# Normalisation, epsilon, the maxima's split, the small rotation's sum and the constant rows move to GpSimd

## What was changed

Five pieces of work move, the estimated times in `work()` and the dependences in `needs()` move with them, and the tables in `LEAD` hold other numbers, so the planned order differs everywhere. `xn_ready` now counts two per unit. `nmx` has two buffers. The output bias is prepared once as a full 128 x 128 tile and added to x by GpSimd between the normalisation and the unit's residual addition.

```diff
     steps = norm_steps(None)
+    if kind in CONSTANT:
+        steps.insert(1, ("bias",))
...
-        "st": [("dve", 1.29), ("pool", 0.64)],
-        "xn": [("dve", 0.64)],
+        "st": [("dve", 1.0), ("pool", 0.85)],
+        "xn": [("pool", 0.8)],
+        "bias": [("pool", 0.75)],
-        "rope": [("dve", 0.8 if low else 1.94)],
+        "rope": [("dve", 0.8)] if low else [("dve", 1.3), ("pool", 1.25)],
-        "stack": [("sp", 3.2)],
+        "stack": [("sp", 7.6)],
-        "parts": [("dve", 0.83)],
+        "parts": [("pool", 1.0)],
-        "out": [("pe", 4.38 if big else 1.26 if low else 0.45), ("dve", 1.63), ("pool", 0.64)],
+        "out": [("pe", 3.7 if big else 0.5), ("dve", 1.35), ("pool", 0.85)],
...
-PER_UNIT = 0.0005
+PER_UNIT = 0.01
...
                 def root(u, ahead):
-                    pool.wait_ge(var_ready, VAR_NO[u, ahead] + 1)
+                    pool.wait_ge(var_ready, 2 * (VAR_NO[u, ahead] + 1))
+                    link(nc.gpsimd.tensor_tensor(var_eps[:, b], mean_var[:, b, :, 1], eps[:], ALU.add))
                     nc.gpsimd.tensor_tensor(rstd[:, b], var_eps[:, b], minus_half[:], ALU.pow).then_inc(rstd_ready, 1)
...
+                def norm(u, ahead):
+                    b = UNITS[u][1]
+                    xn = xn_ffn if ahead else xn_attn
+                    if ahead and u == BATCH:
+                        pool.wait_ge(pv_done, gbase[BATCH - RING + 1])
+                    elif ahead and qbase[u]:
+                        pool.wait_ge(xq_scaled, qbase[u])
+                    elif u > BATCH * ahead:
+                        pool.wait_ge(front_full, FRONT_NO[u - 1, ("xT", ahead)] + 1)
+                    pool.wait_ge(rstd_ready, RSTD_NO[u, ahead] + 1)
+                    for t in range(TILES):
+                        nc.gpsimd.tensor_scalar(xn[:, t, :], x[:, b, t, :], mean_var[:, b, t, 0:1],
+                                                rstd[:, b, t:t + 1], ALU.subtract, ALU.mult).then_inc(xn_ready, 1)
+
+                def negated_maxima(u):
+                    ...
+                    if u:
+                        pool.wait_ge(back_full, BACK_NO[u - 1, ("nm",)] + 1)
+                    src, rest = nmx[:, u % 2], nmx_d[:]
+                    p1, p2, p3 = (nm3[:, :, :, i * HEADS:(i + 1) * HEADS] for i in range(3))
+                    link(nc.gpsimd.tensor_copy(p1, twice(src)))
+                    link(nc.gpsimd.tensor_tensor(rest, src, p1[:, :, 0, :], ALU.subtract))
+                    link(nc.gpsimd.tensor_copy(p2, twice(rest)))
+                    nc.gpsimd.tensor_tensor(p3, twice(rest), p2, ALU.subtract).then_inc(nm_ready, 1)
...
+                    if step == ("rope",) and kind != "lowrank":
+                        pool.wait_ge(rope_ready, 2 * (sbase[u] + 1))
+                        nc.gpsimd.tensor_tensor(small_r, small_r, small_d[:], ALU.add).then_inc(rot_ready, 1)
+                    if step == ("bias",):
+                        pool.wait_ge(xn_ready, 2 * (XN_NO[u, False] + 1))
+                        nc.gpsimd.tensor_tensor(x[:, b], x[:, b], const[kind][:].unsqueeze(1).to_broadcast([P, TILES, DIM]),
+                                                ALU.add).then_inc(const_added, 1)
...
                 def stats(b):
-                        link(nc.vector.bn_stats(stats6[:, t, :], x[:, b, t, :]))
+                        nc.vector.bn_stats(stats6[:, t, :], x[:, b, t, :]).then_inc(dve_link, 1)
+                    dve.wait_ge(dve_link, linked[0])
-                        link(nc.vector.bn_aggr(mean_var[:, b, t, :], stats6[:, t, :]))
-                    nc.vector.tensor_scalar(var_eps[:, b], mean_var[:, b, :, 1], EPS, None, ALU.add).then_inc(var_ready, 1)
+                        nc.vector.bn_aggr(mean_var[:, b, t, :], stats6[:, t, :]).then_inc(var_ready, 1)
...
-                            nc.vector.tensor_tensor(small_r, small_r, sin_part, ALU.add).then_inc(rot_ready, 1)
...
-                        three_parts(nm3, nmx[:], nmx_d[:], nm_ready)
...
-                            if has_const:
-                                last = mm(o, ones[:], const_row[kind][:], False, True)
```

More of the change, by code:

```diff
@@ L47 @@
 SMALL = ("causal", "chunk", "lowrank")
+CONSTANT = ("band", "lowrank")
 UNITS = [(kind, b) for kind in (*ATTENTIONS, "end") for b in range(BATCH)]
@@ L124, in work @@
         "down": [("pe", 1.34)],
-        "res": [("dve", 0.34), ("sp", 0.1)] if kind == "end" else [("dve", 1.63), ("pool", 0.64)],
+        "res": [("dve", 0.34), ("sp", 0.5)] if kind == "end" else [("dve", 1.35), ("pool", 0.85)],
         "qk": [("pe", 1.43), ("dve", 1.56), ("pool", 1.21)] if big else [("pe", 0.72 if low else 1.43)],
-        "rope": [("dve", 0.8 if low else 1.94)],
+        "rope": [("dve", 0.8)] if low else [("dve", 1.3), ("pool", 1.25)],
         "cast": [("act", 0.52)] if big else [("act", 0.52), ("pool", 1.1)],
@@ L154, in needs @@
         if name == "xT":
-            yield (u, ("xq", 1), "pool") if step[1] and AHEAD[kind] == "ffn1" else (u, ("xn", step[1]), "dve")
+            yield u, ("xq", 1) if step[1] and AHEAD[kind] == "ffn1" else ("xn", step[1]), "pool"
         if name == "ffn" and step[1] < 3:
@@ L168, in needs @@
         if name == "nm":
-            yield u, ("parts",), "dve"
+            yield u, ("parts",), "pool"
         if name == "S" and step[1] == 0:
@@ L190, in needs @@
     if eng == "dve":
[L191 to L196, removed]
+        if step == ("xq", 0):
+            yield u, ("xn", True), "pool"
         if step == ("xq", 0) and same:
@@ L218, in needs @@
                 yield u - 1, ("cast", 1), "pool"
-        if name == "parts" and u:
-            yield u - 1, ("nm",), "pe"
+        if step == ("score", 0) and u >= 2:
+            yield u - 2, ("parts",), "pool"
+        if name == "out" and kind in CONSTANT:
+            yield u, ("bias",), "pool"
     if eng == "act":
@@ L228, in needs @@
         elif step == ("cast", 0):
-            yield u, ("rope",), "dve"
+            yield u, ("rope",), "dve" if kind == "lowrank" else "pool"
             if u > BATCH:
@@ L242, in needs @@
     if eng == "pool":
+        if name == "xn":
+            yield (u - BATCH, ("out",), "pool") if step[1] else (u, ("st",) if kind == "band" else ("res",), "pool")
+            if step[1] and u == BATCH:
+                yield BATCH - RING, LAST_V["band"], "pe"
+            elif u > BATCH * step[1]:
+                yield (u - 1, ("xq", 0), "dve") if step[1] and same and AHEAD[kind] == "ffn1" else (u - 1, ("xT", step[1]), "pe")
+        if name == "parts":
+            yield u, ("score", SCORE_FILLS[kind] - 1), "dve"
+            if u:
+                yield u - 1, ("nm",), "pe"
         if step == ("xq", 1):
@@ L276 @@
     "pe": {
[L277 to L282, removed]
+        "tail": {"band": -1.574, "causal": 26.104, "chunk": 10.753, "lowrank": -0.884},
@@ L283 @@
+        "finish": {"causal": -2.336, "chunk": -0.206, "lowrank": -0.262, "end": -0.693},
+        "forward": {"causal": 9.636, "chunk": -0.478, "lowrank": 0.173, "end": -1.16},
+        "operands": {"band": 4.447, "causal": 7.702, "chunk": 18.901, "lowrank": 57.299},
+        "maxima": {"band": 15.183, "causal": -0.256, "chunk": 0.135, "lowrank": -1.548},
+        "back": {"band": -2.437, "causal": -0.43, "chunk": -0.634, "lowrank": -1.541},
     },
     "act": {
-        "tail": {"band": 10.476, "causal": 17.966, "chunk": 26.744, "lowrank": 30.64},
@@ L286 @@
[L286 to L289, removed]
+        "tail": {"band": 53.895, "causal": 17.872, "chunk": 17.73, "lowrank": 16.182},
+        "finish": {"lowrank": -10.956, "end": -33.98},
+        "forward": {"causal": -0.537, "chunk": 17.288, "lowrank": 1.988, "end": 21.987},
@@ L290 @@
+        "operands": {"band": -1.911, "causal": -2.563, "chunk": -3.605, "lowrank": 4.31},
+        "back": {"band": 0.035, "causal": -3.733, "chunk": 11.32, "lowrank": 7.631},
     },
     "dve": {
[L292 to L295, removed]
@@ L296 @@
-        "maxima": {"band": -46.374, "causal": 26.385, "chunk": 0.005, "lowrank": 0.278},
+        "tail": {"band": 24.321, "causal": 37.26, "chunk": 2.316, "lowrank": -0.51},
+        "finish": {"causal": -16.196, "chunk": -16.754, "lowrank": -16.243, "end": -0.226},
+        "forward": {"causal": 0.613, "chunk": 33.846, "lowrank": 11.755, "end": -4.652},
+        "operands": {"band": 33.419, "causal": -10.053, "chunk": 2.99, "lowrank": 16.104},
+        "maxima": {"band": 32.94, "causal": 14.633, "chunk": 16.275, "lowrank": 22.45},
@@ L297 @@
     },
     "pool": {
[L299 to L302, removed]
+        "tail": {"band": 8.427, "causal": 6.479, "chunk": -24.474, "lowrank": 9.213},
+        "finish": {"causal": -25.627, "chunk": -19.656, "lowrank": -10.06, "end": 52.839},
@@ L303 @@
+        "forward": {"causal": 8.336, "chunk": -6.534, "lowrank": 23.043, "end": 42.583},
+        "operands": {"band": 1.34, "causal": -30.392, "chunk": 23.562, "lowrank": 10.007},
```

(83 more changed lines are left out.)

## What the kernel has to compute

```python
m = jnp.mean(x, axis=axis, keepdims=True)
v = jnp.var(x, axis=axis, keepdims=True)
return (x - m) / jnp.sqrt(v + eps)                      # _layernorm
...
x = x + _L0_attn_a_ref(_layernorm(x, axis=-1), ...)     # "band": 16 heads of 64, biases, output bias bo
x = x + _L0_ffn_ref(_layernorm(x, axis=-1), ...)        # "ffn0": integer weights
x = x + _L0_attn_b_ref(_layernorm(x, axis=-1), ...)     # "causal": 16 heads of 8, rotary
x = x + _L0_ffn_ref(_layernorm(x, axis=-1), ...)        # "ffn0" again
x = x + _L1_attn_a_ref(_layernorm(x, axis=-1), ...)     # "chunk": chunks of 64, rotary
x = x + _L1_ffn_ref(_layernorm(x, axis=-1), ...)        # "ffn1": inputs and hidden quantised to FP4 blocks
x = x + _L1_attn_b_ref(_layernorm(x, axis=-1), ...)     # "lowrank": biases, output bias bo
x = x + _L1_ffn_ref(_layernorm(x, axis=-1), ...)        # "ffn1" again
```

## The kernel as it stood

| | |
|---|---|
| median of 3 runs | 2307.32 us (2299.85 to 2311.41) |
| the profiled execution | 2302.39 us, its span 2300.6 us |
| TensorE busy | 1884.8 us (82%), 21385 matmuls |
| VectorE busy | 1554.9 us (68%), 3419 instructions |
| ScalarE busy | 801.2 us (35%), 1298 instructions |
| GpSimd busy | 594.2 us (26%), 561 instructions |
| granted TensorE clock, mean | 0.892 of full speed |

### Profiler output for the unedited kernel

The page is one execution under the profiler, slowest core; times in us unless marked ns, Lnnn a source line. Parts: engine busy times, 40 slices in busy tenths (PEclk is TensorE's granted clock), DMA queues, the critical chain, the costliest instruction groups (busy, mean ns, idle before and its releaser), DMA issues. The chain is left out here.

```text
span 2300.6 us, 51723 instructions
## 1 busy us (share of the span) xinstructions
PE 1884.8 (82%) x21385; PEld 1280.5 (56%) x21385; DVE 1554.9 (68%) x3419; ACT 801.2 (35%) x1298; POOL 594.2 (26%) x561
## 2 busy tenths in 40 slices
PE   3899999999999998788888888787767877778785
PEld 2566666666666656354455456676644544445454
DVE  5745555554545546566666667888888888887874
ACT  0333333333333332243344343433333434344342
POOL 1322222222222202011111111224433434333334
PEclk7999999999999999899999998877778878787786
DMA  4000000000000001222222224333212211122110
GB/s 150 1 1 1 1 1 1 1 1 1 1 2 1 1 1 29 70 49 55 55 66 64 48 62 91 88 98 91 65 45 53 42 42 42 44 63 45 41 32 10
DMA packets 167464, 89.54 MB, mean 39 GB/s; under 512 B 9393, under 2 KB 165810, under 8 KB 166978
## 3 DMA queue, kind: packets, MB, share of 16 engines
q1 hardware_dynamic: 167010, 85.70, 15.7%
q0 software_dynamic: 224, 0.54, 0.1%
HBM read 46.36 MB, written 39.85 MB: 37 GB/s over the span
## 5 line engine op out<-in xcount | busy, mean ns | idle before, releaser
L1252 PE MATMUL slots<-band_r 64*64 64x64 bf16 (+4 forms) x5120 | 420.9, 280 | 108.6 <-DVE nmx L1135 61.6
L1007 ACT ACTIVATE probs<-slots 128x1024 f32<-128x1024 f32 (+1 forms) x416 | 357.4, 891 | 413.0 <-PE slots L1252 409.4
L1135 DVE TENSOR_REDUCE nmx<-slots 128x8 f32<-128x1024 f32 (+2 forms) x352 | 407.6, 1214 | 102.6 <-PE slots L1252 102.3
L1252 PEld LDWEIGHTS slots<-band_r 64*128 64x128 bf16 (+2 forms) x5120 | 201.0, 129 | 311.0 <-issue 138.3
L1178 DVE SCALAR_TENSOR_TENSOR rope_part<-slots,bias_qk,rope_band 128x256 f32<-128x256 f32 x512 | 212.5, 478 | 195.3 <-PE slots L1252 171.1
L1252 PE MATMUL slots<-mask,ident_bf 128*128 128x256 bf16 (+1 forms) x896 | 230.0, 340 | 75.7 <-DMA band_r<-scratch 50.2
L1252 PE MATMUL ctx_ps<-probs,band_va 64*32 64x64 f32 (+4 forms) x5120 | 253.7, 326 | 16.0 <-ACT ctxT L927 10.7
L906 POOL TENSOR_TENSOR band_r<-rope_part 128x512 f32<-128x512 f32 x128 | 164.8, 1287 | 275.4 <-DVE rope_part L1178 275.4
L864 POOL TENSOR_TENSOR rstd<-var_eps,minus_half 128x2 f32<-128x2 f32 x128 | 88.7, 697 | 544.8 <-DVE var_eps L1048 541.5
L1252 PE MATMUL slots<-nmT,pick 64*128 64x256 bf16 (+2 forms) x2560 | 219.6, 244 | 0.1
L1252 PE MATMUL slots<-xT,band_qk 128*128 128x256 f32 x1536 | 201.1, 288 | 7.6 <-DVEq L1184 5.4
(11 more groups left out here) (171 smaller groups left out, 2871.4 us busy)
## 6 DMA issues: line engine op xcount, KB each, us to landing
band_r<-scratch SPq DMA_DIRECT2D x192, 192.0 KB
scratch<-parts SPq DMA_DIRECT2D x96, 192.0 KB, 2.2
scratch<-parts SPq DMA_DIRECT2D x96, 128.0 KB, 2.1
scratch<-parts SPq DMA_DIRECT2D x96, 64.0 KB, 1.8
x<-in_x SPq DMA_DIRECT2D x16, 128.0 KB, 2.6
out<-x SPq DMA_DIRECT2D x16, 128.0 KB, 1.8
band_r<-in_band_qk_a SPq DMA_DIRECT2D x1, 1024.0 KB, 6.4
band_r<-in_band_qk_b SPq DMA_DIRECT2D x1, 1024.0 KB, 8.1
```

Of the source, the lines that this page charges most:

```text
L1007: nc.scalar.activation(probs[:, g % 2, step[2], :, 0:width], slot(u, step).rearrange("p (a n) -> p a n", a=2)[:, :, 0:width], ACT.Exp, sca ...
L1135: nc.vector.tensor_reduce(dst, src, axis=AX.X, op=ALU.max, negate=True).then_inc(free_sem(u, step), 1)
L1252: return nc.tensor.matmul(o, lhsT, rhs, start=start, stop=stop, skip_group_check=shared)
```

## Measured

Faster: a run takes 5.7% less time than it did.

The kernel after takes 2175.14 us (median of 4 runs, 2172.63 to 2175.41), the kernel before beside it 2304.57 us (4 runs, 2299.85 to 2311.41): a ratio of 0.943 with a 95% interval of 0.9407 to 0.9454, 129 us less. The profiled execution's span is 2173.3 us against 2300.6.

What follows compares the result with a forecast made beforehand. TensorE was taken to bound the band stage and VectorE the later stretch, until TensorE limits there too. 2307 less 10 (constant rows) less 70 (40% of some 175 us) gave about 2225 us, range 2160 to 2300.

Steps and rivals of the forecast that it cites:

- The main mechanism: Work taken from VectorE pays behind the band stage, where VectorE is busy 130.85 of 150 us; 70 us expected back.
- Band stage bound by TensorE: In the band stage TensorE is busy 281.76 of 300 us, so relieving VectorE, with 161.32 us of work, brings nothing.
- Constant rows: 32 constant-row matmuls leave TensorE in the band stage, 32 later; at 324 ns each 10 us, and as much later.
- Share of VectorE's work that comes back: Behind the band stage, 40% of the work taken from VectorE was expected back as time, 70 us.
- some 175 us: Estimated part behind the band stage of the normalisations, rotation's sum and split taken from VectorE.
- The reason given for 40%: Behind the band stage, moved pieces wait in GpSimd's fixed queue, and TensorE, with three PSUM slots, becomes the limit.
- GpSimd's price: GpSimd takes about 0.4 us per normalised tile, a little over half its 726 ns for twice the columns.
- the strongest way to a slower kernel: Split and normalisation, directly before TensorE's work, wait about 2 us more in GpSimd's queue, 48 times plus 64 feed-forward normalisations.
- the 2340 named there: Time in us forecast if GpSimd's queue waits gave back all the gain and more; slower had a chance of 0.13.

## Looking back

### Why the prediction was right, and where it was not

The forecast was 2225 us in a range of 2160 to 2300; measured were 2175, so direction and range held and the size was short by 50 us. The main mechanism held: VectorE's relief pays behind the band stage, and inside the band stage only the constant rows pay. Two terms of the sum were too small, two reasons failed, and the planned order, which it did not price and which is worth 79 us with the moved work, fell the right way: that is luck.

**Main cause.** Work left VectorE behind the band stage, where it was the engine that the others waited for in the last stages (125 of 150 us busy from 1750 to 1900 us, TensorE 115), and the constant rows left TensorE. With the planner's priorities, and its estimate for the DMA that brings the stacked operands, the same on both sides, moving the work brought the time from 2373.34 us to 2253.73, 120 us. With VectorE made to run the moved operations again as dead work in the new order, the kernel took 2311.89 us, all of the gain and 7 us more; with the constant rows put back alone it took 2212.65 us. The two do not simply add, since 137 and 37 us exceed the 129 gained. From the 12th band unit to the last lowrank unit the time went from 1530 us to 1414. How the gain divides between the small stages is open: the lowrank stage went from 566 us to 457, but in the kernel after 15 of the 32 FP4 feed-forward layers had their tokens quantised before it began, against 7, and VectorE's load put back cost 40 us in that stage and 96 us in causal and chunk before it.

**Band stage bound by TensorE: right.** It was said that VectorE's relief brings nothing there and the constant rows about 10 us, nearly all on the path. The 12th band unit came 12.6 us earlier, about 1.05 us a unit, and with the constant rows back on TensorE it came at 730.9 us, where the kernel before had it (730.1). VectorE's load put back cost 4 us up to that point.

**Constant rows: too small a term.** The prediction priced 32 matmuls in the band stage at 10 us, from the 324 ns of one, and as many later, and the sum carried only the first 10. The count was half of what runs: each of the 32 additions of the row in a stage stands in the trace as two matmuls, 64, and the row it cited has 60 of them in its window. Put back alone all 128 cost 37.5 us, 29 of them in the lowrank stage: in that stage an added matmul cost 0.45 us though it is busy 0.329.

**Share of VectorE's work that comes back: too small a term.** 40% of some 175 us, 70 us, was expected. What the constant rows do not explain of the 129 us is about 92 us, 52% of that. But the 175 us were short as well: they leave out epsilon, 24.7 us, and the trace of the kernel before has 200 us of the moved pieces behind the 12th band unit, of which 92 are 46%. The statistics, whose two tiles no longer wait for each other, took another 28 us off VectorE that the sum did not have, and the new order has its part in the 92 us; how much each brought is not shown. In the new order about 70% of dead work added to VectorE behind the 12th band unit proved to be on the path (133 of 194 us).

**The reason given for 40% failed.** TensorE was to become the limit once VectorE thinned out. In the lowrank stage it did not: from 1750 to 1900 us VectorE is still busy 129 of 150 us and TensorE 118, and TensorE's waits for VectorE add up to 189 us, as before (187). Instead the units go by faster under the same pressure, and TensorE's own work shrank with the clock: 0.85 granted in that window where it had been 0.78, and 1.00 between 1000 and 1150 us where it had been 0.91. Of the 94 us that TensorE is less busy, only 31 are removed matmuls. Whether the higher clock is a cause of the gain or follows from the fuller TensorE is not shown; it does not set the time alone, since with the constant rows put back the mean was 0.940, above the 0.930 of the kernel after, in a kernel 37.5 us slower. Nor has what lies behind the band stage one limit: from 1000 to 1150 us, with causal units, TensorE was the fuller engine already before (124 of 150 us, VectorE 95) and is more so after (136 and 85).

**GpSimd's price: wrong by two.** A normalised tile was put at 0.4 us, from half a two-operand addition of twice the columns. It takes 0.79 us on GpSimd. On VectorE its median was 0.346 us. All moved pieces together took 226 us on VectorE and take 349 on GpSimd. It cost little here, since GpSimd had room: TensorE's waits for GpSimd rose by 26 us in all, not by the 2 us for each of 48 small units and 64 normalisations, 224 us, that the strongest way to a slower kernel supposed. Added to the forecast these would have made 2449 us; the 2340 named there is about what is left if all 175 us had come back from VectorE.

**What the prediction left out: the plan.** Every order changed with the tables. With the work moved but the old priorities kept the kernel took 2253.73 us, so the new ones are worth 79 us on the moved work. A truer estimate for the DMA that brings the stacked operands, 7.6 us in place of 3.2, with the old priorities and no work moved, gave 2373.34 us, and priorities searched for that work 2347.27 us. So the plan alone did not bring the gain in any order tried. How far the work of before could come with priorities chosen on the chip stays open. From the 12th band unit to the last lowrank unit it took 1530 us or more in every order tried, against 1491 and 1414 with the work moved.

### What to carry to other kernels

Work moved to an engine on which it takes one and a half times as long can still pay where the first engine paces the stage and the second is mostly idle; read that from the windows of each stage, not from the average. In a kernel whose order is planned from estimated times, tables tuned for one set of numbers need not survive a correction of one of them (here it cost about 65 us): change an estimate and the priorities together, and compare kernels with the same tables before giving a share to the work and a share to the plan. Times by stage help to tell the two apart, but count first what each order does ahead: a stage can look shorter because its work was done in the one before.

### What the runs showed of the hardware

VectorE and GpSimd can hold each other up on SBUF operands. The timeline of the kernel after, VectorE, a quantisation of tokens (start, duration, operation):

```profile
1814.48 0.42 DVE L623 TENSOR_REDUCE band_va<-band_va 128x16 f32<-128x256 f32 x1 [0.22 <-DVE band_rb L630]
1814.93 1.18 DVE L624 TENSOR_SCALAR band_va<-band_va 128x16 f32<-128x16 f32 x1
1816.14 0.25 DVE L625 RECIPROCAL band_va<-band_va 128x16 f32<-128x16 f32 x1
1816.43 1.69 DVE L626 TENSOR_TENSOR band_va<-band_va 128x256 f32<-128x256 f32 x1
1818.15 1.36 DVE L629 TENSOR_SCALAR band_va<-band_va 128x256 int32<-128x256 int32 x1
```

And GpSimd in the same stretch:

```profile
1814.39 1.68 POOL L631 TENSOR_TENSOR band_rb<-band_rb 128x704 f32<-128x704 f32 x1 [2.98 <-DVEq L1170]
1816.15 1.69 POOL L632 TENSOR_TENSOR band_rb<-band_rb 128x704 f32<-128x704 f32 x1
1817.92 1.45 POOL L633 TENSOR_TENSOR band_r<-band_rb 128x704 f32<-128x704 f32 x1
```

The `tensor_scalar` on 16 columns took 0.174 us in the kernel before, where no GpSimd operation was running when it began; here it takes 1.18 and ends 0.04 us after GpSimd's. The multiplication (0.424 us before) takes 1.69 and the bitwise operation (0.293) 1.36, each ending shortly after the GpSimd operation that ran when it began. The `tensor_reduce` at 1814.48 is not held up. Over the span these three groups of 32 took 87.1 us of VectorE where they had taken 28.6: 58 us of VectorE's gain were lost there. The 61 operations of the three groups that were held up had all begun during a GpSimd operation with two input tiles that GpSimd ran in the kernel before as well (the end of the quantisation and the split of the operands into parts, lines 631 to 633, 984 and 988); in the kernel before none of the three groups began during a GpSimd operation. So the operations that hold VectorE up here are not the moved ones; what is new is when they run. GpSimd's normalisation held up none of the 11 multiplications and 11 bitwise operations that began during it: they took 0.42 and 0.29 us.

The kernel before had its own share of it: its normalisation had a median of 346 ns on VectorE, but up to 1432 ns and a mean near 500, for all 256 about 40 us more than at the median. The other way round, two of GpSimd's normalisations that began 0.22 us into VectorE's multiplication of 0.89 us took 1.51 us instead of 0.79.

The Trainium skill, "SBUF — State Buffer", section "Who interferes with whom", says that the two engines share one port pair, that whichever of the two instructions starts first holds it to its end, that VectorE needs it in a two-port mode, which `tensor_scalar` can enter, or with two SBUF inputs against a GpSimd instruction that reads SBUF, and that `tensor_reduce` on trn2 never does. The trace agrees where GpSimd's operation has two input tiles, and for `tensor_reduce`, which took 404 to 421 ns in all 32 of its cases. It does not agree for GpSimd's normalisation: it reads SBUF, and the 11 multiplications with two SBUF inputs that began during it took 0.42 us, as when undisturbed.
